# Layer 0's expert biases as one fp32r product of 96 rows, and the router's weight parts side by side

**Profiler page.** The page is one execution under the profiler, slowest core; times in us unless marked ns, Lnnn a source line. Parts: engine busy times, 40 slices in busy tenths (PEclk is TensorE's granted clock), DMA queues, the critical chain, the costliest instruction groups (busy, mean ns, idle before and its releaser), DMA issues. The chain is left out here.

```text
span 1562.1 us, 21460 instructions
## 1 busy us (share of the span) xinstructions
PE 1343.2 (86%) x7253; PEld 1105.5 (71%) x7253; DVE 1075.4 (69%) x1809; ACT 737.9 (47%) x1174; POOL 744.8 (48%) x654
## 2 busy tenths in 40 slices
PE   5999869999689999965899879999898899999950
PEld 4787647776477777744899868988666677777740
DVE  5677757332378888866787456776478688888847
ACT  4121023000078888852355444444234588888840
POOL 1445520000288887834664423333055576777734
PEclk9899979999899999986899989999999899999985
DMA  4000030000275657642210010002176899999938
GB/s 169 1 1 27 27 109 28 1 0 0 72 268 183 213 158 262 205 152 77 56 55 15 1 34 4 1 1 81 57 268 227 291 343 334 335 342 338 332 56 322
DMA packets 81810, 212.71 MB, mean 136 GB/s; under 512 B 20425, under 2 KB 23497, under 8 KB 79291
## 3 DMA queue, kind: packets, MB, share of 16 engines
q1 hardware_dynamic: 50075, 133.14, 23.6%
q0 software_dynamic: 31120, 77.38, 17.6%
q10 hardware_dynamic: 528, 1.05, 0.2%
HBM read 208.75 MB, written 46.79 MB: 164 GB/s over the span
## 5 line engine op out<-in xcount | busy, mean ns | idle before, releaser
L66 PE MATMUL bank<-e_w_hi,e_xt_hi 128*96 128x384 f32 (+1 forms) x444 | 168.9, 380 | 3.4 <-DVE e_w_lo L2750 3.4
L68 PE MATMUL bank<-e_w_hi,e_xt_lo 128*96 128x384 f32 (+1 forms) x444 | 161.4, 363 | 0.0
L67 PE MATMUL bank<-e_w_lo,e_xt_hi 128*96 128x384 f32 (+1 forms) x444 | 160.9, 362 | 0.0
L1064 POOL DMA_INDIRECT e_w_raw<-in_w_gate_up,r_load_of x47 | 53.7, 1143 | 215.3 <-issue 215.3
L2639 POOL DMA_INDIRECT sums<-e_y,r_target_of x64 | 105.6, 1650 | 73.9 <-DMA sums<-e_y,r_target_of 39.8
L1189 DVE TENSOR_TENSOR e_w_lo<-e_w_raw,e_w_hi 128x2048 fp32r<-128x2048 f32 x47 | 107.8, 2293 | 33.7 <-ACT e_w_hi L1148 29.6
L231 POOL TENSOR_TENSOR a_read<-a_read_n 128x256 f32<-128x256 f32 x64 | 50.3, 786 | 104.1 <-DVE a_read_n L452 104.1
L1056 POOL DMA_INDIRECT e_xg<-rows,r_token_of x47 | 92.9, 1977 | 14.3 <-issue 14.3
L1770 POOL TENSOR_TENSOR q_g_lo<-q_gf,a_g 128x512 fp32r<-128x512 f32 x32 | 41.6, 1301 | 111.1 <-ACT a_g L1932 111.1
L1148 ACT ACTIVATE e_w_hi<-e_w_raw 128x2048 fp32r<-128x2048 f32 x47 | 89.7, 1909 | 0.0
L66 PE MATMUL bank<-e_w_hi,e_ht_hi 128*96 128x512 f32 (+1 forms) x222 | 87.6, 395 | 2.4 <-DVE e_ht_lo L2762 1.2
(11 more groups left out here) (486 smaller groups left out, 4525.7 us busy)
## 6 DMA issues: line engine op xcount, KB each, us to landing
r_early<-in_w_gate_up SPq DMA_DIRECT2D x38, 768.0 KB
r_early<-in_w_down SPq DMA_DIRECT2D x17, 768.0 KB
results<-e_y SPq DMA_DIRECT2D x47, 256.0 KB
rows<-resid SPq DMA_DIRECT2D x8, 1024.0 KB, 4.4
resid<-in_w_down SPq DMA_DIRECT2D x10, 768.0 KB
resid<-in_w_gate_up SPq DMA_DIRECT2D x10, 768.0 KB
e_w_raw<-in_w_gate_up SPq DMA_DIRECT2D x10, 768.0 KB
r_w_first<-in_w_gate_up SPq DMA_DIRECT2D x6, 768.0 KB
```

Of the source, the lines that this page charges most:

```text
L66: pe.matmul(out, a_hi, b_hi, start=start, stop=False)
L67: pe.matmul(out, a_hi, b_lo, start=False, stop=False)
L68: return pe.matmul(out, a_lo, b_hi, start=False, stop=stop)
L1064: pool.indirect_dma_start(w1_raw[p][:, :], None, io["w_gate_up0"], bass.IndirectOffsetOnAxis(k.load_of[:, c:c + 1], 0), bounds_check=E0 * ...
```

**Old kernel.**

| what | value |
|---|---|
| time, median of 3 runs | 1567.06 us (1562.08 to 1571.72) |
| the profiled execution's own time, and its span | 1562.08 us, 1562.1 us |
| 215.0 to 250.0 us (turning, router) | TensorE busy 25.47 us, VectorE 15.13, ScalarE 16.36; granted clock 0.76 |
| 250.0 to 279.3 us (top two, positions, chunk 0's gate and up) | TensorE busy 28.81 us, VectorE 26.86, ScalarE 7.11; clock 1.00 |
| 279.3 to 418.0 us (down of chunk 0 to the stage's end) | TensorE busy 131.90 us, VectorE 41.13, ScalarE 9.61; clock 0.99 |

**Computes.**

```python
def _experts_all(x, g, gb, w1, b1, w2, b2):
    y = jax.nn.gelu(jnp.einsum('bsd,edf->bsef', x, g) + gb, approximate=False)
    y = y * (jnp.einsum('bsd,edf->bsef', x, w1) + b1)
    return jnp.einsum('bsef,efd->bsed', y, w2) + b2

aff = jax.nn.sigmoid(jnp.einsum('bsd,de->bse', x, wa))
topk_p, topk_i = jax.lax.top_k(aff, K)
topk_p = topk_p / jnp.sum(topk_p, axis=-1, keepdims=True)
combine = jnp.sum(jax.nn.one_hot(topk_i, E, dtype=x.dtype) * topk_p[..., None], axis=2)
routed = jnp.einsum('bsed,bse->bsd', _experts_all(x, rg, rgb, rw1, rb1, rw2, rb2), combine)
shared = jnp.sum(_experts_all(x, sg, sgb, sw1, sb1, sw2, sb2), axis=2)
return x + shared + routed
```

**Patch.** The product of the biases becomes one fp32r product of 96 rows: three groups of 32 rows, each 16 experts, two shared and 14 of zeros, that pair the high part of the combine weights with the high part of the biases, high with low, and low with high. The bias rows are loaded three times, ScalarE rounds them and the turned combine weights, and VectorE subtracts for the low parts (`comb_lo`). The combine weights are written three times, into a tile that GpSimd fills first. The router weights' high and low parts stand in columns 0 to 15 and 16 to 31 of one stationary operand; two products, with the high and the low part of the tokens, give the sums of both, which are turned back unsquashed, added by VectorE and only then put through the sigmoid.

```diff
-        comb_aug = sb("comb_aug", [P, NT, EA])
...
-        b2 = sraw[0:EA, 1, 0:D]
-        comb_t = sraw[0:EA, 1, D:3 * D].rearrange("p (c t) -> p c t", c=2)
+        KB = 96
+        b2_raw = sraw[0:KB, 1, 0:D]
+        comb_aug = sraw[:, 1, D:D + NT * KB].rearrange("p (t r) -> p t r", r=KB)
+        comb_part = comb_aug.rearrange("p t (g r) -> p t g r", g=3)
...
+        comb_t = lambda c: xt_lo[0:KB, c % 2, 0:CH]
+        b2_hl = xt_lo[0:KB, 2, 0:CH]
...
-        wa_hi, wa_lo = (at_col[:, :, :].rearrange("p a s -> p (a s)")[:, n * KD * P:(n + 1) * KD * P].rearrange("p (b n) -> p b n", b=KD)
-                        for n in range(2))
-        aff_t = hf[0:E0, :, :]
+        wa = at_col[:, :, :].rearrange("p a s -> p (a s)")[:, 0:KD * P].rearrange("p (b n) -> p b n", b=KD)
+        aff_t = hf[0:2 * E0, :, :]
...
-        s_back, s_aff = k.sem("s0_turned_back"), k.sem("s0_affinity")
+        s_back, s_add, s_aff = k.sem("s0_turned_back"), k.sem("s0_logit_parts_added"), k.sem("s0_affinity")
...
+        s_cz, s_b2hi, s_b2lo, s_ctl = (k.sem("s0_" + n) for n in ("comb_zeroed", "b2_hi", "b2_split", "comb_split"))
...
-                sp.dma_start(b2, io["b2"]).then_inc(s_b2, 16)
+                sp.dma_start(b2_raw, io["b2"]).then_inc(s_b2, 16)
...
-                pool.memset(wa_hi[:, :, :].bitcast(F32), 0.0).then_inc(s_waz, 1)
-                pool.memset(wa_lo[:, :, :].bitcast(F32), 0.0).then_inc(s_waz, 1)
+                pool.memset(wa.bitcast(F32), 0.0).then_inc(s_waz, 1)
...
-                pool.memset(comb_aug[:, :, :], 1.0).then_inc(s_const, 1)
...
+                pool.wait_ge(s_wlo, 3)
+                pool.memset(comb_aug, 0.0).then_inc(s_cz, 1)
+                pool.wait_ge(s_cz, 1)
+                pool.memset(comb_part[:, :, :, E0:EA], 1.0).then_inc(s_cz, 1)
...
-                        mm = mm3(pe, bank[6 + c % 2][:, :], wa_hi[:, b, :], wa_lo[:, b, :], xt_hi[:, b, t], xt_lo[:, b, t], b == 0, b == KD - 1)
+                        pe.matmul(bank[6 + c % 2][:, :], wa[:, b, :], xt_hi[:, b, t], start=b == 0, stop=False)
+                        mm = pe.matmul(bank[6 + c % 2][:, :], wa[:, b, :], xt_lo[:, b, t], start=False, stop=b == KD - 1)
...
-                        mm = pe.transpose(bank[5][:, i * E0:(i + 1) * E0], aff_t[:, c % 2, j * P:(j + 1) * P], k.ident[0:E0, 0:E0])
+                        mm = pe.transpose(bank[5][:, i * 2 * E0:(i + 1) * 2 * E0], aff_t[:, c % 2, j * P:(j + 1) * P], k.ident[0:2 * E0, 0:2 * E0])
...
-                        pe.wait_ge(s_aff, 1)
+                        pe.wait_ge(s_add, 2)
...
-                        pe.wait_ge(s_cts, c)
+                        pe.wait_ge(s_ctl, c)
...
-                        mm = pe.transpose(bank[0 if c else 1][0:EA, j * P:(j + 1) * P], comb_aug[:, c * TC + j, :], k.ident[:, :])
+                        mm = pe.transpose(bank[0 if c else 1][0:KB, j * P:(j + 1) * P], comb_aug[:, c * TC + j, :], k.ident[:, :])
...
-                        pe.wait_ge(s_b2, 16)
-                    pe.wait_ge(s_cts, c + 1)
+                        pe.wait_ge(s_b2lo, 1)
+                    pe.wait_ge(s_ctl, c + 1)
...
-                        mm = pe.matmul(bank[6 + i % 2][:, :], comb_t[:, c % 2, t], b2, start=False, stop=True)
+                        mm = pe.matmul(bank[6 + i % 2][:, :], comb_t(c)[:, t], b2_hl, start=False, stop=True)
...
                    if n == 0:
                        pe.wait_ge(s_col, 1)
+                        pe.wait_ge(s_ctl, 1)
...
-                act.wait_ge(s_waz, 2)
-                act.activation(wa_hi[:, :, 0:E0], wa_raw[:, :, :], ACT.Copy).then_inc(s_whi, 1)
...
-                def sigmoid(c):
+                act.wait_ge(s_waz, 1)
+                act.activation(wa[:, :, 0:E0], wa_raw[:, :, :], ACT.Copy).then_inc(s_whi, 1)
...
+                def logit_parts(c):
                    act.wait_ge(s_lg, c + 1)
...
-                    act.activation(aff_t[:, c % 2, :], bank[6 + c % 2][0:E0, :], ACT.Sigmoid).then_inc(s_sig, 1)
+                    act.activation(aff_t[:, c % 2, :], bank[6 + c % 2][0:2 * E0, :], ACT.Copy).then_inc(s_sig, 1)
...
-                        sigmoid(n // 4 - 1)
-                sigmoid(NC - 1)
-                act.wait_ge(s_back, NC)
-                act.activation(aff[:, :, :].rearrange("p t e -> p (t e)"), bank[5][:, 0:NT * E0], ACT.Copy).then_inc(s_aff, 1)
+                        logit_parts(n // 4 - 1)
+                logit_parts(NC - 1)
+                act.wait_ge(s_add, 2)
+                act.activation(aff[:, :, :], aff[:, :, :], ACT.Sigmoid).then_inc(s_aff, 1)
...
-                    act.wait_ge(s_wlo, 3)
+                    if c == 0:
+                        act.wait_ge(s_b2, 16)
+                        act.activation(b2_hl, b2_raw, ACT.Copy).then_inc(s_b2hi, 1)
...
-                    act.activation(comb_t[:, c % 2, :], bank[0 if c else 1][0:EA, :], ACT.Copy).then_inc(s_cts, 1)
+                    act.activation(comb_t(c), bank[0 if c else 1][0:KB, :], ACT.Copy).then_inc(s_cts, 1)
...
+                def comb_lo(c):
+                    if c == 0:
+                        vec.wait_ge(s_b2hi, 1)
+                        vec.tensor_tensor(b2_hl[32:64], b2_raw[32:64], b2_hl[32:64], ALU.subtract).then_inc(s_b2lo, 1)
+                    vec.wait_ge(s_cts, c + 1)
+                    vec.tensor_tensor(comb_t(c)[64:KB], bank[0 if c else 1][64:KB, :], comb_t(c)[64:KB], ALU.subtract).then_inc(s_ctl, 1)
...
                def top2():
+                    vec.wait_ge(s_back, NC)
+                    both = bank[5][:, :].rearrange("p (t l e) -> p t l e", l=2, e=E0)
+                    vec.tensor_copy(aff[:, :, :], both[:, :, 1, :]).then_inc(s_add, 1)
+                    vec.wait_ge(s_add, 1)
+                    vec.tensor_tensor(aff[:, :, :], both[:, :, 0, :], aff[:, :, :], ALU.add).then_inc(s_add, 1)
...
-                    vec.tensor_tensor(comb_aug[:, :, 0:E0], prod[:, 0:NT, :], prod[:, NT:2 * NT, :], ALU.add).then_inc(s_ca, 1)
+                    vec.wait_ge(s_cz, 2)
+                    vec.tensor_tensor(comb_part[:, :, :, 0:E0], prod[:, 0:NT, :].unsqueeze(2).to_broadcast([P, NT, 3, E0]),
+                                      prod[:, NT:2 * NT, :].unsqueeze(2).to_broadcast([P, NT, 3, E0]), ALU.add).then_inc(s_ca, 1)
...
-                split_lo(0, wa_lo[:, :, 0:E0], wa_raw[:, :, :], wa_hi[:, :, 0:E0])
+                split_lo(0, wa[:, :, E0:2 * E0], wa_raw[:, :, :], wa[:, :, 0:E0])
...
                hidden(0, 3)
+                comb_lo(0)
...
                            hidden(c + 1, u)
+                            if u == 0:
+                                comb_lo(c + 1)
...
-        "b2": np.concatenate([l0("rb2"), l0("sb2")], 0),
+        "b2": np.concatenate([np.concatenate([l0("rb2"), l0("sb2"), np.zeros((14, D), np.float32)], 0)] * 3, 0),
```

More of the change, by code:

```diff
@@ L638, in _ @@
                           allow_small_or_imprecise_dtypes=True).then_inc(s_const, 1)
-                pool.wait_ge(s_const, 9)
+                pool.wait_ge(s_const, 8)
                 pool.affine_select(out=upper[:, :], in_=upper[:, :], compare_op=ALU.is_gt, fill=0.0,
                                    base=0, pattern=[[1, P]], channel_multiplier=-1).then_inc(s_const, 1)
+                pool.wait_ge(s_wlo, 3)
+                pool.memset(comb_aug, 0.0).then_inc(s_cz, 1)
+                pool.wait_ge(s_cz, 1)
+                pool.memset(comb_part[:, :, :, E0:EA], 1.0).then_inc(s_cz, 1)
             @block.tensor
@@ L717, in prefix @@
                     pe.wait_ge(s_sel, 1)
-                    pe.wait_ge(s_const, 10)
+                    pe.wait_ge(s_const, 9)
                     pe.matmul(bank[0][:, 0:256], upper[:, :], sel[:, :], start=True, stop=True)
@@ L852, in top2 @@
                     step(vec.tensor_copy(argf[:, :, :], arg[:, :, 0:2].rearrange("p t k -> p k t")))
-                    vec.wait_ge(s_const, 10)
+                    vec.wait_ge(s_const, 9)
                     sync()
```

**Estimate beforehand.** The stage was taken as bounded by TensorE almost everywhere. The bias products' 14.5 us, with the front level and later chunks charged nothing, took 1567.1 us to 1552.5 us; range 1546 to 1560 us.

**Effect.** New time over old: 0.9876, so faster.

With the change the kernel takes 1549.19 us (1548.74 to 1558.27, 4 runs) against 1566.28 us before (1562.08 to 1571.72, 4 runs): a ratio of 0.9876, 95% interval 0.9845 to 0.9908 (the two medians alone divide to 0.9891). The profiled executions, each near the fast end of its kernel's runs, differ by 15.2 us (spans 1546.9 and 1562.1 us). The stage itself, from ScalarE's first rounding of a turned chunk to the start of the last residual sum, went from 196.52 to 182.18 us, 14.34 us less; it began 1.25 us earlier, and what follows it is alike (1144.1 us before, 1144.5 us after). The medians differ by 17.1 us; executions of one kernel lie up to 10 us apart.

What follows compares the result with a forecast made beforehand.

Steps and rivals of the forecast that it cites:

- the fp32 bias product behind each of 16 token tiles: Behind each token tile, on the path that sets the end: one fp32r product instead saves 16 x 0.91 = 14.5 us.
- The mis-sized step: Bias product's price on TensorE before the change: 1.37 us between starts less one ordinary step, so 1.14 us.
- A premise that fell: Bias product on TensorE: as one fp32r product it should cost one step, 0.23 us, whatever its rows.
- The front: Router to first down product: 2.9 to 4.2 us added against 3.7 us saved, so level, at most 1 us better.
- The router's two products for three: Router on TensorE: loses 16 of 48 products, 16 x 0.23 = 3.7 us, little of it expected to stay.
- copy, add and sigmoid: Chain ahead of the first down product: these replace one copy, about 0.4 us each with handovers, 1 us in all.
- The table load: ScalarE, at the router's sigmoid: up to 1.3 us more if it loads a table there.
- Wider combine weights and two subtractions: VectorE ahead of the first down product: 0.5 us for writing weights three times, 0.69 us for each subtraction.
- The rival: Serial combine-weight work stalls TensorE 4 us in each of four chunks, front loses 3 us: 1571.5 us; no separate chance given.
- The extra subtraction of the later chunks: VectorE in later chunks: it falls where VectorE waits for products, so nothing was charged.

**Why the prediction was right on the side and short in its main term.**

The forecast was 1552.5 us, 0.9% faster, with a range of 1546 to 1560 us; 1549.19 us was measured, by the ratio of the runs 1.24% faster (0.92% to 1.55%). The forecast gave "within 1%" the larger chance, 0.58, and "faster by over 1%" 0.38; the measured ratio lies in the second, with an interval that reaches into the first.

**The main cause** is what the forecast named: the fp32 bias product behind each of 16 token tiles. The down tiles were 4.045 us apart and are 3.035 us apart. Twelve ordinary products at 0.2325 us are 2.79 us of that, so the bias product's price fell from 1.255 to 0.245 us, and 16 x 1.01 = 16.2 us left TensorE's path. In the profiled executions the stage, from ScalarE's first rounding of a turned chunk to the last residual sum, became 14.34 us shorter. The terms add to about that: 16.2 us and 2.75 us that the router gave, less 1.9 us of longer chain on VectorE and about 2.5 us of lower clock, make 14.5 us. Of the lower clock 1.5 us lie ahead of the first residual sum and about 1 us behind a 3.15 us wait for the table of tokens (granted clock 0.50 for 4 us, 0.68 before). With the biases' half of the change alone the stage was 12.35 us shorter and the ratio 0.990; with the router's half alone it was 1.60 us shorter and the ratio 0.9988 (0.9959 to 1.0018), not to be told from none. Either half alone lost 1.5 us to a lower clock late in the stage that the whole change did not lose, so these stage times are no exact shares. That the stage's 14.34 us lie so near the forecast's 14.5 us is luck in part: a larger saving and losses to the clock, neither foreseen, offset each other.

**The mis-sized step** is the old price, forecast as 1.14 us by the starts around the product, and so 0.91 us saved for each. It ended the count at the next product's start; the weight load behind the bias product was late as well, so the following product also took 0.34 us to its successor in place of 0.23 us. In the kernel before, its late load, with which the product starts, and its successor:

```profile
287.47 0.19 PEld L66 LDWEIGHTS bank<-s_w_hi,s_h_hi 128*128 128x128 f32 x1 [0.76 <-issue]
287.81 0.39 PE L67 MATMUL bank<-s_w_lo,s_h_hi 128*128 128x512 f32 x1
```

Measured over a whole tile the saving is 1.01 us, 1.6 us more in sixteen.

**A premise that fell** is that an fp32r product costs one step, whatever its number of rows. Run as one fp32r pass over the same 18 rows, low parts left out, tiles were 3.415 us apart; in fp32 padded to 96 rows 3.647 us. As a table of the product's price, with 2.79 us for the twelve others taken off:

| | 18 rows | 96 rows |
|---|---|---|
| fp32 | 1.255 us | 0.857 us |
| fp32r | 0.625 us | 0.245 us |

So about 0.6 us of the 1.01 us came from fp32r and 0.4 us from the rows, which the forecast did not count as a saving. In fp32r at 18 rows the weight loads stand idle for 0.36 us ahead of the product's load and 0.25 us ahead of the next; at 96 rows neither gap is there. In fp32 the 0.36 us is gone at 96 rows as well. What makes the loads late at 18 rows is not shown, and which row count ends it between 18 and 96 was not tried. The Trainium skill, "TensorEngine Tiling (Array Packing)", section Key Properties, says that a change of tiling mode drains TensorE; the two gaps would agree with that if the 18-row product ran in another mode than its neighbours, which no run here shows. The Trainium skill, "FP8 and Floating Point Precision", section TensorE Precision Notes, gives true fp32 four passes; 0.857 us is 3.7 steps of 0.2325 us, which agrees roughly.

**The front, forecast level, came out level,** by partly other terms. The router's two products for three, 3.7 us less on TensorE, started VectorE's search for the top two experts 2.75 us earlier, so copy, add and sigmoid cost the 1 us forecast. The table load cost nothing: it ran beside VectorE's copy and add. Wider combine weights and two subtractions took 1.9 us, as forecast, and the first down product started 1.04 us earlier in the stage than before. Not foreseen was the price of the longer wait that this made for TensorE: 2.4 us ahead of the first down product, after which the granted clock was 0.51 for 3.3 us, near its lower level of 1.2 GHz, and seven steps took 0.43 us: 1.5 us more. With the biases' half alone the same wait was 2.3 us and no fall followed, so the fall is not regular. Moving the three instructions of the table's columns behind the two subtractions took wait and fall away together in its profiled execution, and the first residual sum came 3.98 us earlier; 3.50 us were left at the stage's end. The timed runs alone do not show this gain.

**The rival,** a 4 us stall in each chunk by turning, copying and subtracting the combine weights, did not come: the only such wait was the first, of 2.4 us. The extra subtraction of the later chunks, charged at nothing, showed no price: TensorE never waited for it there.

**The rest.** The medians differ by 17.1 us and the stages by 14.3 us. That gap is not settled: executions of one kernel differ by about 10 us, and one trace was kept of each kernel.

**What to carry to other kernels.**

Price a product by the period of the whole repeated group and not by the starts around it: a product that stops weight loads from running ahead charges the next one too (0.11 us here). A product of few rows among products of 128 rows can cost more in gaps than padding it with useful or zero rows would (0.4 us here, 18 rows against 96), so all three products of a split, laid side by side in the rows of one, were cheaper than the rounded product of 18 rows alone. Work taken off TensorE ahead of a wait is only worth what the waiting chain leaves; order that chain so that what TensorE needs next comes first (3.5 us of the stage here, in one trace).

**What the runs showed of the hardware that was not expected.**

The granted clock does not answer equal pauses equally. After a 2.4 us wait it fell to 0.51 with the whole change, and after 2.3 us at the same place it stayed at 1.00 with the biases' half alone. Behind the same 2.8 us pause near the stage's end it was 1.00 for 4 us before, with the whole change and with the table's columns moved behind the subtractions, and 0.61 to 0.68 in the other four (either half alone, 18 rows in fp32r, 96 rows in fp32). Behind the 3.1 to 3.2 us wait for the table of tokens it fell in all seven traces, to between 0.50 and 0.68. Differences of 1 to 2 us in this stage can come from that alone.

The last stage of experts, where the DMA engines' busy share is 0.99 to 1.01 (1200 to 1400 us), is the same code in all kernels. From the issue of its first weights to the first read of its sums it took 303 us before and with the change, 311 us with the table's columns moved and 312 us with the router's half alone: a difference of the size of the spread between runs of one kernel. Its cause is not shown.
